# Score step of a tile in two halves, with a projection or feed-forward products between them

## What was changed

The score step of a tile becomes two steps of eight heads each. The first takes the waits and the mask, the second raises `s_full`. In TensorE's list the second half of tile 1 stands behind the projection Q0.3, which before followed the whole score step, and the second half of tile 0 stands behind the first feed-forward products F0.0. The lists of the other engines stay as they were.

```diff
--- before.py
+++ after.py
@@ -48,8 +48,8 @@
     "lb": {
         "pe": """
             D0.1'' P0.0' D0.2'' P0.1' V0.0' Q0.0 R1.0' Q0.1 R1.1' V0.1' R1.2' R1.3' Q0.2 O0.0' S1.0' Q0.3
-            O0.1' Q0.4 W0.0' P1.0' P1.1' V1.0' Q0.5 V1.1' O1.0' Q1.0 O1.1' R0.0 W1.0' Q1.1 N0.0' R0.1 Q1.2
-            R0.2 R0.3 Q1.3 B0.0' S0.0 F0.0' F0.1' F0.2' D0.0' Q1.4 Q1.5""",
+            S1.1' O0.1' Q0.4 W0.0' P1.0' P1.1' V1.0' Q0.5 V1.1' O1.0' Q1.0 O1.1' R0.0 W1.0' Q1.1 N0.0' R0.1 Q1.2
+            R0.2 R0.3 Q1.3 B0.0' S0.0 F0.0' S0.1 F0.1' F0.2' D0.0' Q1.4 Q1.5""",
         "act": """
             g0.1'' g0.2'' e0.0' e0.1' v1.0' p0.0' h0.0 p0.1' v1.1' q0.0 r1.0' q0.1 r1.1' r1.2' r1.3' q0.2
             o0.0' o0.1' q0.3 e1.0' e1.1' p1.0' p1.1' v0.0 v0.1 o1.0' q1.0 o1.1' x0.0' q1.1 r0.0 r0.1 q1.2 r0.2
@@ -1272,23 +1272,25 @@
                     last.then_inc(c.s_full, 1)
 
 
-                def scores_32(u, t, _):
-                    if u >= 1:
-                        pe.wait_ge(c.o_ready, c.G * u)
-                    pe.wait_ge(c.qk_stored, (u + 1) * QK)
-                    for n in range(P // QB):
-                        for i in range(2):
-                            r, lo = slice(HD * i, HD * (i + 1)), HD * i + (QB if n or t % 2 else 0)
-                            mm(sc[i][QB * n:QB * (n + 1), :], identb[r, lo:lo + QB], mask[r, 0, :], stop=False)
+                def scores_32(u, t, i):
+                    if i == 0:
+                        if u >= 1:
+                            pe.wait_ge(c.o_ready, c.G * u)
+                        pe.wait_ge(c.qk_stored, (u + 1) * QK)
+                        for n in range(P // QB):
+                            for k in range(2):
+                                r, lo = slice(HD * k, HD * (k + 1)), HD * k + (QB if n or t % 2 else 0)
+                                mm(sc[k][QB * n:QB * (n + 1), :], identb[r, lo:lo + QB], mask[r, 0, :], stop=False)
                     b, cols = tile_of(t)
-                    for h in range(c.H):
+                    for h in range(i * c.H // 2, (i + 1) * c.H // 2):
                         r = slice(HD * (h % 2), HD * (h % 2) + HD)
                         for n in range(P // QB):
                             first = cols.start + QB * (n - 1)
                             last = mm(sc[h % 2][QB * n:QB * (n + 1), (h // 2) * 2 * QB:(h // 2 + 1) * 2 * QB],
                                       qT[r, h // 2, t * P + QB * n:t * P + QB * (n + 1)],
                                       kT[r, h // 2, b, first:first + 2 * QB], start=False)
-                    last.then_inc(c.s_full, 1)
+                    if i == 1:
+                        last.then_inc(c.s_full, 1)
 
 
                 def turn_p_32(u, t, i):
```

## The computation

```python
def local_attention(q, k, v):          # window w = 32, q/k/v: b, h, n, d
    bq, bk, bv = (z.reshape(b, h, nw, w, d) for z in (q, k, v))
    bk2, bv2 = look(bk), look(bv)      # window before, own window
    sim = jnp.einsum('bhwie,bhwje->bhwij', bq, bk2) * QK_SCALE
    sim = jnp.where(mask, -jnp.finfo(sim.dtype).max, sim)
    attn = jax.nn.softmax(sim, -1)
    return jnp.einsum('bhwij,bhwje->bhwie', attn, bv2)

for i in range(6):
    x = attn_layer(shift_tokens(x), Wqkv[i], q_scale[i], k_scale[i], Wo[i]) + x   # l2norm, rotary, local_attention
    x = ffn_layer(shift_tokens(x), ln_g[i], ln_b[i], W1[i], b1[i], W2[i], b2[i]) + x  # a * gelu(gate)
```

## Where the time went without the edit

| what | before |
| --- | --- |
| time, median of 3 runs | 792.09 us (791.63 to 792.89) |
| span of the profiled execution, slowest core | 785.8 us (cores 776.2 to 785.8 us) |
| PE busy | 654.9 us, 83% |
| PEld busy | 451.0 us, 57% |
| DVE busy | 505.4 us, 64% |
| ACT busy | 404.3 us, 51% |
| POOL busy | 415.9 us, 53% |
| the chain that ended last, by engine | PE 63%; DVE 15%; ACT 8%; issue 7%; POOL 6% |
| idle of PE before score products (`sc<-kT,region`) | 15.3 us, all of it "issue" |

### Profiler output for the unedited kernel

The page is one execution under the profiler, slowest core; times in us unless marked ns, Lnnn a source line. Parts: engine busy times, 40 slices in busy tenths (PEclk is TensorE's granted clock), DMA queues, the critical chain, the costliest instruction groups (busy, mean ns, idle before and its releaser), DMA issues.

```text
span 785.8 us, 24330 instructions; the slowest of 8 cores (776.2 to 785.8 us)
## 1 busy us (share of the span) xinstructions
PE 654.9 (83%) x10002; PEld 451.0 (57%) x10002; DVE 505.4 (64%) x1067; ACT 404.3 (51%) x726; POOL 415.9 (53%) x767
## 2 busy tenths in 40 slices
PE   3998478999979899999989979989658756988985
PEld 1676325666656666667666656666535623666663
DVE  2446557787768777777867757866336644666752
ACT  1446125665646566565747555746227213566552
POOL 3000167867684768686857766756027017457430
PEclk9999879999999999999999999999879767999997
DMA  6200041111152115212421332111030030000000
GB/s 164 68 3 2 23 152 44 37 50 36 44 170 50 36 44 170 53 34 74 156 57 30 95 108 71 37 43 40 5 87 21 1 82 7 1 1 2 1 3 13
DMA packets 29998, 41.53 MB, mean 53 GB/s; under 512 B 5656, under 2 KB 19008, under 8 KB 29120
## 3 DMA queue, kind: packets, MB, share of 16 engines
q1 hardware_dynamic: 29888, 39.98, 18.3%
HBM read 22.13 MB, written 0.26 MB: 28 GB/s over the span
## 4 chain that ended last, share of the span: by engine, by line
PE 63%; DVE 15%; ACT 8%; issue 7%; POOL 6%; SPq 1%; DMA 1%; POOLq 0%; DVEq 0%; ACTq 0%
PE proj L1127 17%; PE acc L1127 11%; PE sc L1127 10%; PE turn L1127 6%; PE ops L1127 6%; PE turn L1250 3%; PE turn L1349 3%; PE turn L1298 2%; DVE ssq L928 2%; DVE rcs L934 2%; PE turn L1177 2%; DVE rcs L935 2%; PE acc L1131 2%; ACT oT L616 1%; ACT pbuf L616 1%
## 5 line engine op out<-in xcount | busy, mean ns | idle before, releaser
L1127 PE MATMUL proj<-wqkv,hT 128*128 128x512 f32 x336 | 186.0, 644 | 15.3 <-DVE rcs L935 9.5
L562 POOL TENSOR_TENSOR rcs<-rcs 128x512 f32<-128x512 f32 x112 | 141.8, 1272 | 87.1 <-DVE rcs L935 85.9
L575 POOL TENSOR_TENSOR rcs<-rcs,inv 128x512 f32<-128x512 f32 x112 | 114.8, 1049 | 1.6
L928 DVE TENSOR_REDUCE ssq<-region 128x8 f32<-128x512 f32 x112 | 75.8, 676 | 50.1 <-ACT region L667 28.7
L667 ACT ACTIVATE region<-proj 128x512 f32<-128x512 f32 x112 | 66.9, 597 | 51.7 <-PE proj L1127 51.4
L1127 PEld LDWEIGHTS proj<-wqkv,hT 128*128 128x128 f32 x336 | 55.2, 199 | 40.9 <-DVE rcs L935 19.5
L935 DVE TENSOR_TENSOR rcs<-proj,rots 128x512 f32<-128x512 f32 x112 | 76.3, 681 | 0.0
L934 DVE TENSOR_TENSOR rcs<-proj,rots 128x512 f32<-128x512 f32 x112 | 76.3, 681 | 0.0
L1250 PE MATMUL turn<-ident,rcs 128*128 128x128 f32 x448 | 66.1, 282 | 9.3 <-POOL rcs L575 9.2
L1250 PEld LDWEIGHTS turn<-ident,rcs 128*128 128x128 f32 x448 | 53.0, 144 | 34.1 <-POOL rcs L575 17.6
L616 ACT ACTIVATE oT<-turn 128x512 f32<-128x512 f32 x72 | 43.2, 600 | 56.6 <-PE turn L1349 55.8
(11 more groups left out here) (201 smaller groups left out, 1358.1 us busy)
## 6 DMA issues: line engine op xcount, KB each, us to landing
v_win<-v_tile SPq DMA_DIRECT2D x96, 130.0 KB, 2.4
wqkv<-in_L0f_wqkv SPq DMA_DIRECT2D x6, 1536.0 KB, 8.1
v_win<-v_tile SPq DMA_DIRECT2D x72, 65.0 KB, 2.1
wo<-in_L0f_wo SPq DMA_DIRECT2D x6, 512.0 KB, 9.6
w<-in_L0f_w SPq DMA_DIRECT2D x6, 341.0 KB
wqkv<-in_L1f_wqkv SPq DMA_DIRECT2D x2, 768.0 KB, 7.5
rows<-in_lb_rows SPq DMA_DIRECT2D x6, 128.0 KB, 4.0
w<-in_L0f_w SPq DMA_DIRECT2D x6, 128.0 KB
```

What stands on the lines that cost most here:

```text
L562: pool.tensor_tensor(rc[k % 4], rc[k % 4], rs[k % 4], ALU.add).then_inc(c.summed, 1)
L575: pool.tensor_tensor(v, v, f, ALU.mult).then_inc(c.roped, 1)
L928: dve.tensor_reduce(ssq[:, u % 2, 8 * j:8 * j + 8], sq[k % 2].rearrange("p (h d) -> p h d", d=HD), AX_X, ALU.add).then_inc(c.sum_ready, 1)
L1127: return pe.matmul(o, l, r, start=start, stop=stop, skip_group_check=True)
```

## A guess before measuring

TensorE was taken to set the pace in the six-layer stage, with waits for fetched instructions in score steps. Covering gaps (6.7 to 13.5 us) less some 2 us for later maxima gave net 8 us: 784.3 us, range 778.5 to 791.0.

## Timing with the edit

The edit saved 1.1% of the run time.

| | before | changed |
| --- | --- | --- |
| time, median of 4 runs each | 792.49 us (791.63 to 794.74) | 783.0 us (779.93 to 784.14) |
| ratio of the times | | 0.9891 (0.9864 to 0.9918) |
| span of the profiled execution, slowest core | 785.8 us | 778.1 us (its own time 779.93 us) |
| first to twelfth residual, mean of 8 cores | 415.1 us | 406.6 us |
| from the twelfth residual to the end, mean of 8 cores | 218.8 us | 219.1 us |

The last two lines are worked out from the starts of the row "x<-acc,xi_all" (L984) on each core. All of the gain lies inside the six-layer stage.

What follows compares the result with a forecast made beforehand.

Steps and rivals of the forecast that it cites:

- The idle pieces in the score steps: TensorE's 13.5 us of "issue" waits in six pieces before score products, read as running out of fetched instructions.
- A projection in between: Between the score step's halves, a 1.12 us projection lets fetching catch up; one per gap gives 6 x 1.12 = 6.7 us.
- as in the value steps: Value steps, halves of 64 products with a projection between, show no such piece; ending all gaps likewise gives 13.5 us.
- A stall reaches the end nearly whole: Six-layer stage: gaps in TensorE's score steps lengthen the period between residuals by nearly their whole length.
- The maxima of the second tile: VectorE's maxima wait for the second half, up to 1.12 us later; 0.1 to 0.2 us on 12 blocks, some 2 us.
- the earlier feed-forward products even out: First tile: feed-forward products come earlier but must wait for the normed input, which evens out.
- The count of six: Six idle pieces before score products in the six-layer stage, 13.5 us in all, each to be covered by one projection.
- The upper bound: Ending all idle pieces in the score steps, as in the value steps, gives 13.5 us.
- The prediction's own pair of periods: Residual to residual in the six-layer stage: 35.61 us without a gap, 37.84 us with a gap of 1.54 us.
- Net 8 us: Whole kernel: gain from covered gaps less later maxima, net 5 to 11 us, taken as 8; chance of faster 0.82.
- The other side: Gaps follow instruction count and only move; later maxima delay 12 x 0.3 us, about 796 us; chance of slower 0.10.

## Looking back

### Why the prediction was right, and the term that it lacked

The main cause: in the six-layer stage TensorE ran out of instructions inside the score steps, because the next 256 had not arrived, and the long products that now stand between the halves make those 256 instructions last 1.1 to 1.4 us longer, which gives the fetch that much more time. The stalls fell from 15.6 to 8.4 us a core and the stage by 8.5 us (415.1 to 406.6 us, means of 8 cores); the kernel went from 792.5 to 783.0 us. That the stalls are waits for instructions was shown by moving nothing but the program's place: 88 instructions put ahead of the stage sent the stalls to other score steps, brought them down to 11.2 us and the time to 784.6 us, and with 256 instructions they were back in the same steps, 15.9 us.

- **"The idle pieces in the score steps are TensorE running out of fetched instructions in a burst."** Right. Each stands at the same place in a piece of 256 instructions and ends 1.1 to 1.6 us after a 16 KB packet of instructions. The burst is only half of it, though. Behind 44 of the 52 stalls of 1 us or more (8 cores, kernel before) the packet started 2.4 to 7.6 us after TensorE had entered the piece, where about 1 us is usual, and 36 of the 52 pieces ran over 3 us. Only at one place, on all 8 cores, was the burst alone enough: the piece ran 1.4 us there with a packet in time.
- **"A projection in between covers about 1.1 us per stall, 6.7 us; at best all 13.5 us go, as in the value steps."** The lower figure is near what came: 7.1 us less over some 7 stalls. Part of that is luck: 0.9 of the 7.1 us come from the last block, where no projection is left to stand between the halves. The count of six was one too few, since the waits were read only up to 530 us and the stage goes on to 567 us; with seven the same rule gives 7.8 us. The upper bound was out of reach, because the packets are late. The two largest stalls stand beside weight loads, with the 16 DMA engines 92% busy from 222 to 231 us; they shrank only from 4.1 to 3.1 us and from 3.6 to 2.4 us on average.
- **"A stall reaches the end nearly whole."** This was too little, and it is the term the sum lacked. The prediction's own pair of periods had it: the one with a stall of 1.54 us was 2.23 us longer (37.84 against 35.61 us). After a stall the records show TensorE at 1.2 GHz for some microseconds: after one of 1.87 us the granted clock was 0.54 over the next 3.4 us, and a projection took 2.08 us where it takes 1.13 us in the changed kernel. The time at half clock fell from 16.6 to 7.7 us a core. By difference the clock is worth some 4 us: the stage lost 8.5 us, the stalls 7.1 us, and the cost in the next point takes back 2.7 us. That is an estimate and no run tests it; nine microseconds fewer at half clock would be 4.5 us if TensorE never waited. The Trainium skill ("Trainium Architecture — The Big Picture", The five engines, in one table) names 1.2 GHz and 2.4 GHz as TensorE's clocks, and the trace agrees as to the two levels.
- **"The maxima of the second tile start later, 0.1 to 0.2 us a pass, some 2 us; the earlier feed-forward products even out."** Right in kind, perhaps a little small: the five periods without a large stall became 0.50 us longer together although their small stalls fell by 0.7 us, so some 0.25 us a pass, 2.7 us over the eleven periods (an estimate from one trace of each kernel). The cost is seen in VectorE's waits on the slowest core: those for the scores rose from 3.5 to 13.9 us up to 530 us, those for the gelu fell from 12.8 to 2.1 us, and in a period without a stall nothing came of it: 35.62 us before, 35.83 us after.
- **Net 8 us, 784.3 us.** Measured 9.5 us, 783.0 us. (792.1 us less 8 is 784.1; no term stands behind the other 0.2.) That it came out so near is in part luck: the lacking clock term and the cover taken too large balanced. The 8 stood for a cover of about 10 less 2, and the traces put 7.1 for the cover and some 4 for the clock, less 2.7, which is the 8.5 us of the stage.
- **The other side was the stalls moving to other steps, 796 us.** The change leaves the number of instructions as it was, so the places stayed and only the lengths changed. Where they do move, as with the 88 instructions, the kernel became faster by luck of the places.

Cutting only tile 1's step gave 787.6 us, cutting only tile 0's 788.0 us, against 792.1 us in the one run of the kernel before beside them: about half each by the slowest core, 3.7 and 6.4 us by the mean of the cores. Putting the projection ahead of a whole score step left the stalls at 15.6 us and gave 796.6 us, because the projections then waited 16.6 us for their bank instead of 7.3 us. The changed kernel with the 88 instructions ahead of the stage took 775.8 us with 4.7 us of stalls, 8.8 us under the kernel before with the same 88; that the gain should be smaller there, where fewer stalls are left to cover, did not come out.

What stays open: why so many packets of instructions start late where no weights are loaded, and how much of the gain is the clock. The stalls in tile 0 rose to 10.4 us in the one trace with only tile 1 cut, half of it by late packets near 346 us on all 8 cores instead of two; why they were late there isn't known. A shift by 88 instructions takes 7.5 us off the time and only 2.8 us off the stage in the traces, but a trace is one execution: by the spans of the timed runs beside each other (one of the kernel before, two of the shifted one) the mean core went from 784.5 to 778.6 us, 5.9 us less.

### What to carry to other kernels

Look for "issue" idle inside runs of very short products; count TensorE's instructions modulo 256 at the place where it resumes, and look at the packets of its instruction queue beside it. Look also at how long after entering a piece its packet starts. With a packet in time (about 1 us) a run of 256 instructions had to last some 3.5 us here (an estimate); behind a late one, pieces took 5.1 to 9.2 us with their stall on the core shown above. If such a run is shorter, put long products into it, as here one projection of 1.1 us into a step of 272 instructions. And time a shifted copy of the program before a result of 1% is put down to a change of order: 88 instructions ahead of the stage were worth nearly as much as the change.

### What the runs showed of the hardware

- A 16 KB packet of TensorE's instructions took 0.9 to 1.7 us ahead of the stalls of the kernels before and changed, and TensorE resumed 1.1 to 1.6 us after its end.
- The same piece of the program stalled or not by the start of its packet: 3.26 us after it was entered, core 0 stalled for 1.8 us at 346 us; 0.48 us after, core 6 did not stall.
- Beside a weight load the packet started late: TensorE entered a piece at 228.2 us and the packet started at 231.1 us, when the load of 2.7 MB was nearly through; near 455 us it was 6.9 us. Stalls next to such loads reached 5.0 us on one core of the kernel before.
- A stall of 1.87 us was followed by 3.4 us at a granted clock of 0.54.
- A chain of small products into one and the same part of a bank was slow: 92 recorded of 128 product instructions of 64 x 32 by 64 columns took 10.02 us, against 0.84 us for 64 of the same form in a score step, which goes round four groups of rows and two banks. Which of the differences does it was not tested.
